# Loads of the edges' places moved from SyncE's queue to ScalarE's, in a graph network on one core

## The edit

The loads of `slot_in` are issued by ScalarE, on its own queue and with a semaphore of their own; SyncE issues two loads for each chunk in place of three and no longer waits for `slot_step`. In ScalarE's program the loads of step g stand behind the copy of step g-3's transposed records and the copy of step g-6's result, so both copies now come two pipeline steps later in its program than they did beside its loads. ScalarE reads the four chunk starts from a table, as SyncE does. TensorE no longer waits for the places, and VectorE waits for them one instruction later.

```diff
@@ load_chunks (SyncE)
                     sp.wait_ge(S("own_hot_ready"), g.back(4).done())
                     sp.sem_inc(S("sp_go"), 1)
-                    sp.wait_ge(S("slot_step"), g.back(4).done(SLOT_STEPS))
-                    sp.sem_inc(S("sp_go"), 1)
                 for u in range(U):
                     sp.dma_start(xr[:, r, u, :], rec_d[bass.ds(firsts[u], P), :]).then_inc(S(f"rec_in{r}"), 16)
                     sp.dma_start(rows[:, r, u], ids_d[1:2, bass.ds(firsts[u], P)].broadcast_to([P, P])
                                  ).then_inc(S(f"rec_in{r}"), 16)
-                    sp.dma_start(slot_in[:, r, u:u + 1], pos_d[bass.ds(firsts[u], P), :]).then_inc(S(f"rec_in{r}"), 16)
@@ bring (ScalarE)
-                g = of(4)
+                g = of(6)
...
-                g = of(1)
+                g = of(3)
...
+                g = of(0)
+                if g is not None:
+                    r = g.slot(4)
+                    firsts = four(mybir.EngineType.Activation, chunk_edge, g, LINEAR)
+                    if g.back(4).exists():
+                        act.wait_ge(S("slot_step"), g.back(4).done(SLOT_STEPS))
+                        act.sem_inc(S("act_go"), 1)
+                    for u in range(U):
+                        act.dma_start(slot_in[:, r, u:u + 1], pos_d[bass.ds(firsts[u], P), :]).then_inc(S(f"slot_in{r}"), 16)
 
             act.wait_ge(S("x_t_clear"), 1)
-            edge_pipeline(act, SUPER, 4, bring)
+            act.wait_ge(S("chunks_ready"), 1)
+            act.wait_ge(S("tail_out"), 16)
+            edge_pipeline(act, SUPER, 6, bring)
@@ bring (TensorE)
-                    pe.wait_ge(S(f"rec_in{r}"), g.uses(4, 16 * 3 * U))
+                    pe.wait_ge(S(f"rec_in{r}"), g.uses(4, 16 * 2 * U))
@@ bring (VectorE)
-                dve.wait_ge(S(f"rec_in{r}"), g.uses(4, 16 * 3 * U))
+                dve.wait_ge(S(f"rec_in{r}"), g.uses(4, 16 * 2 * U))
...
                 dve.scalar_tensor_tensor(beyond, lane_node[:, bass.ds(g.at * U, U)], lane_rest, dst_col, ALU.add, ALU.is_le
                                          ).then_inc(small, 1)
+                dve.wait_ge(S(f"slot_in{r}"), g.uses(4, 16 * U))
                 dve.tensor_tensor(to_spare, spare[:, g.slot(SLOTS) * U:(g.slot(SLOTS) + 1) * U], slot_in[:, r], ALU.subtract).then_inc(small, 1)
```

## The computation

```python
row, col = (edge_index[0], edge_index[1])
d_raw = (edge_weight / CUTOFF)[:, None]
edge_input = jnp.concatenate([x[row], x[col], edge_attr, d_raw], axis=-1)
h = jax.nn.silu(edge_input @ ew1 + eb1)
m_ij = jax.nn.silu(h @ ew2 + eb2)
agg = jax.ops.segment_sum(m_ij, row, num_segments=x.shape[0])
node_in = jnp.concatenate([x, agg], axis=-1)
upd = jax.nn.silu(node_in @ nw1 + nb1) @ nw2 + nb2
```

## Where the time went without the edit

| | |
|---|---|
| time, median of 3 | 13190.94 us |
| the profiled execution | 13184.56 us, its span 13182.9 us |
| PE, PEld busy | 58%, 46% |
| DVE, ACT, POOL busy | 44%, 36%, 47% |
| granted TensorE clock over the span | 0.644 |
| loads of places (`pos_d`) by SyncE's queue | 1660, 0.5 KB each |
| the chain that ended last, share of SyncE's queue (SPq) | 18% |

### Profiler output for the unedited kernel

How to read it: one execution, slowest core, us unless ns; L and a number is a source line. 1 busy time by engine, 2 the same in 40 slices (tenths; PEclk the granted TensorE clock), 3 DMA queues, 4 the chain that set the end, 5 groups by cost and what they waited for, 6 DMA issues and landing times.

```text
span 13182.9 us, 233718 instructions
## 1 busy us (share of the span) xinstructions
PE 7610.8 (58%) x51162; PEld 6036.2 (46%) x51163; DVE 5742.3 (44%) x26032; ACT 4694.3 (36%) x11438; POOL 6180.8 (47%) x7564
## 2 busy tenths in 40 slices
PE   1035555555558999985666666566644444444444
PEld 1024444444447888863443444344433444433343
DVE  6921111111113334345666666666654444444444
ACT  3001111111113444434444444444434444444444
POOL 0024544444446666634444444444435555555554
PEclk9986666666668999985555555555555555555555
DMA  2024444434443222212111111111121111111112
GB/s 70 0 80 74 75 73 74 75 74 74 75 75 75 71 71 71 71 35 45 37 36 35 36 36 36 35 36 36 36 23 20 20 19 19 19 19 19 20 20 21
DMA packets 1228354, 604.57 MB, mean 46 GB/s; under 512 B 857033, under 2 KB 1078268, under 8 KB 1227452
## 3 DMA queue, kind: packets, MB, share of 16 engines
q1 hardware_dynamic: 1058444, 277.96, 13.0%
q0 software_dynamic: 168976, 303.12, 9.4%
q10 hardware_dynamic: 320, 18.20, 0.4%
HBM read 465.25 MB, written 151.48 MB: 47 GB/s over the span
## 4 chain that ended last, share of the span: by engine, by line
issue 24%; another core or an unknown queue 20%; DVE 19%; SPq 18%; PE 15%; DVEq 3%; ACT 1%; DMA 0%; POOL 0%; ACTq 0%; POOLq 0%
SPq L434 5%; SPq L433 5%; SPq L436 5%; PE ps_all L908 3%; PE ps_all L918 3%; PE ps_all L935 3%; PE ps_all L932 2%; DVE acc L1173 1%; DVE arena L1397 1%; SPq L368 1%; DVE arena L1371 1%; DVE shift L1438 1%; DVE arena L1442 1%; DVEq L358 1%
## 5 line engine op out<-in xcount | busy, mean ns | idle before, releaser
L653 POOL DMA_INDIRECT arena<-table,arena x3616 | 3484.3, 964 | 3867.2 <-DVE arena L1483 2546.6
L603 POOL DMA_INDIRECT z_s<-arena x1660 | 1596.5, 962 | 1757.1 <-ACT arena L698 1296.6
L1031 PE MATMUL ps_all<-arena 128*128 128x8 bf16 (+1 forms) x10848 | 443.4, 169 | 3062.2 <-DVE arena L1474 3013.5
L1031 PEld LDWEIGHTS ps_all<-arena 128*128 128x128 bf16 x10848 | 402.8, 108 | 3198.7 <-DVE arena L1474 2992.4
L1043 PE MATMUL ps_all<-arena 128*128 128x132 f32 (+1 forms) x7232 | 1833.0, 433 | 1.8 <-DVE acc L1500 1.8
L1043 PEld LDWEIGHTS ps_all<-arena 128*128 128x128 f32 x7232 | 1628.8, 329 | 2.6 <-issue 2.6
L774 ACT ACTIVATE arena<-lanes_b,arena 128x128 bf16<-128x128 bf16 x3616 | 1152.8, 389 | 874.4 <-issue 402.8
L705 ACT ACTIVATE arena<-ps_all 18x512 f32<-18x512 f32 x415 | 243.2, 586 | 3347.2 <-PE ps_all L895 2293.8
L1248 DVE SCALAR_TENSOR_TENSOR arena<-arena,lane_rest 128x4 f32<-128x4 int32 (+1 forms) x415 | 93.5, 225 | 2780.8 <-DMA arena<-pos_d 2608.6
L895 PE MATMUL ps_all<-ident,arena 128*18 128x128 f32 x1660 | 384.3, 378 | 1557.9 <-DMA arena<-pos_d 1505.7
L1463 DVE TENSOR_TENSOR arena<-arena,ps_all 128x16 f32<-128x16 f32 (+1 forms) x904 | 147.3, 163 | 2418.9 <-remote 2384.2
(11 more groups left out here) (253 smaller groups left out, 15960.2 us busy)
## 6 DMA issues: line engine op xcount, KB each, us to landing
arena<-z_s SPq DMA_DIRECT2D x452, 264.0 KB, 2.6
arena<-ids_d SPq DMA_DIRECT2D x1660, 64.0 KB
arena<-table,arena POOLq DMA_INDIRECT x3616
arena<-rec_d SPq DMA_DIRECT2D x1660, 10.0 KB
arena<-pos_d SPq DMA_DIRECT2D x1660, 0.5 KB
z_s<-arena POOLq DMA_INDIRECT x1660
rec_d<-in_rec ACTq DMA_DIRECT2D x1, 16160.0 KB, 60.1
arena<-ids_d SPq DMA_DIRECT2D x904, 4.0 KB
```

The costliest lines, as they stand in the source:

```text
L603: pool.indirect_dma_start(z_s, bass.IndirectOffsetOnAxis(ap=slot[:, g.slot(SLOTS), u:u + 1], axis=0), z_out[:, g.slot(SLOTS), u, :], None) ...
L653: pool.indirect_dma_start(g_rows[:, r, u * step + CODE_WORDS:(u + 1) * step], None, tables[n], bass.IndirectOffsetOnAxis(ap=ids[:, r, 0, u ...
L1031: mm = pe.matmul(ps[5][:, u * 2 * heads:(u + 1) * 2 * heads], turned[:, g.slot(SLOTS), 0, u * P:(u + 1) * P], lk[:, part, :], start=(part ...
```

## Timing with the edit

The kernel now needs 1.4% less time.

The changed kernel took 13002.08 us (median of 6 runs, 12991.54 to 13017.99), the kernel before 13190.05 us beside it (13175.14 to 13196.47): ratio 0.9861, 95% interval 0.9848 to 0.9874. It is faster, by 188 us in place of the 790 forecast.

What follows compares the result with a forecast made beforehand. SyncE's issue rate bounds the bring stage: 7.7 us a step less 2.06 gives 5.6, taken as 5.8 with GpSimd's stores close; 1.9 us x 415 = 790 us saved, so 12400 us, 8 times in 10 between 12230 and 12700.

Steps and rivals of the forecast that it cites:

- the 790 forecast: Bring stage, 415 steps: 1.9 us saved a step, from 7.7 to 5.8 us, 790 us in all.
- SyncE's program as the limit: Bring stage: bound by the rate at which one queue's program can issue, not by bytes; 7.7 us a step.
- What one issue costs: SyncE in the bring stage: issues 0.51 to 0.52 us apart, so four fewer of twelve save 2.06 us a step.
- The 1.5 us beside SyncE's issues taken as fixed: SyncE's bring step: 1.5 us of start reads, waits and small gaps beside 6.2 us of issues; 5.6 us after.
- ScalarE's part: Bring stage: four issues about 2.1 us, some 4.6 us a step with copies, below SyncE's; later copies covered by slots.
- GpSimd as the next limit: Bring stage: four stores 4.74 us plus 0.7 to 1.0 us between steps, so 5.4 to 5.7 us a step.

## Looking back

### Why the prediction was wrong

**SyncE's program as the limit: right.** The claim was that the bring stage, whose loads were moved, waits for the rate at which SyncE can issue, not for bytes. After the change TensorE still idled 225.0 of 500 us before its transposes, released by SyncE's loads, and loads of ids with an eighth of the bytes left a step at 7.32 us (7.23 with all). With GpSimd's stores left out, SyncE's program alone set the step, 4.83 us.

**What one issue costs: right.** Four issues were to be worth 4 x 0.515 = 2.06 us a step. Where SyncE ran undisturbed it issued every 0.52 us, and with GpSimd's stores left out eight issues and all around them took 4.83 us a step. The Trainium skill, "DMA: Bandwidth & Descriptors", section "Issuing engines are not separate DMA queues", says that issuing from several engines at once saves only the sequencer's own time for starting the transfers. This case agrees: the bytes were the same, and SyncE's four issues of 0.52 us were what could be saved.

**The 1.5 us beside SyncE's issues taken as fixed: the step that failed.** A step of 7.7 us held twelve issues of 0.515 us and 1.5 us more. The prediction called these reads of the starts, waits and small gaps, and kept them unchanged when it wrote 5.6 us a step for SyncE. Measured after the change: 7.23 - 8 x 0.517 = 3.1 us beside the issues. About 0.7 us are reads, waits and loop (4.83 - 8 x 0.517). The rest was time in which SyncE's whole program stood still (stalls), register instructions of 0.03 us taking up to 0.72, and it grew when the loads moved. With 4.83 us for SyncE's own program after, and as an estimate 4.83 + 4 x 0.517 + 0.07 for one wait = 6.97 us before, the stalls cost 7.77 - 6.97 = 0.8 us a step before and 7.23 - 4.83 = 2.4 us after, net of what SyncE makes up behind a stall. Of 2.14 us saved a step 1.6 came back as stalls and 0.54 were left; times 415 steps that is 224 us, against 188 measured and 210 by which the stage shrank.

**The main cause.** Most of the saving was lost to stalls of SyncE's program that GpSimd's indirect stores cause. With those stores left out of the changed kernel SyncE's time beyond its usual gaps fell from 3.3 to 0.1 us a step, not one gap above 0.56 us was left, the step fell from 7.23 to 4.83 us and the kernel to 0.9028 of the kernel before (0.9861 with them). Stores cut from 528 to 64 bytes a row left the step at 7.42 us and the stalls at 3.4 us; ids loaded to 32 rows in place of 128 left 7.28 us; and with no loads of places at all the step was still 6.93 us. So it is the making of the stores, 128 rows each, not their bytes, nor the rows of SyncE's loads, nor, beyond 0.3 to 0.5 us a step, the second queue. What holds SyncE's program meanwhile, no run shows, nor whether taking the trace has a part in it.

**Why the stalls cost more after: told by the traces, not shown by a run.** Runs of stalls began over 10 times as often where stores were running within 2 us behind VectorE's start of a step as where stores ran at another moment (0.96 against 0.07 a us after, 1.79 against 0.07 before). There were fewer runs after, 0.7 a step in place of 1.0, but they lasted 6.1 us in the mean in place of 1.4. A run that begins amid a step's four stores ends about 0.9 us behind the last store of a step. Before, 45% of VectorE's steps began amid stores, with 0.57 us of them left; after, 91%, with 3.39 us left. ScalarE's copy of the result, which releases the stores, now stood behind its four issues, and the stores began 4.8 us behind VectorE's comparison in place of 2.5. This delay is not all: with no loads of places the stores began 2.5 us behind the comparison, as before the change, yet 83% of VectorE's steps began amid them, with 1.81 us left, and SyncE's time beyond its usual gaps was 2.8 us a step (1.5 before, 3.3 after). There the shorter step alone brings VectorE's next step into the stores, so a shorter step can give part of itself back, whatever shortens it. That is an argument from three traces: a wait added to GpSimd's program, which was to move the stores, did not move them, in either kernel, and so tested nothing.

**What starts a run is open.** That the large comparison does is ruled out: cut from 512 to 4 columns a lane it left 7.30 us a step and 3.3 us beyond the usual gaps. VectorE's small operations, TensorE's transposes and the landing of the loads fall at the same moment and were not told apart. The Trainium skill, "SBUF — State Buffer", section "Who interferes with whom", says that a VectorE tensor_tensor with both inputs in SBUF contends with GpSimd's reads. The trace agrees, for GpSimd: of 400 stores that overlapped the comparison in the changed kernel 118 took over 1.05 us (1.28 in the mean, where 0.96 is usual), no other store did, and none with the comparison cut. It says nothing of SyncE, and SyncE's stalls stayed.

**ScalarE's part: its time was about right, its side effect missed.** Its four issues took 1.85 us in the mean, and 2.1 was foreseen. "Its copies come later in its program, but by whole steps that the slots cover" looked at whether data would be ready, not at when the copy would release GpSimd within a step; the trace shows that moment 2.2 us later behind VectorE's start.

**GpSimd as the next limit: put too high, and not reached.** The prediction gave GpSimd 0.7 to 1.0 us between two steps' stores and so 5.4 to 5.7 us a step. In the changed kernel GpSimd's stores ran 0.96 us long, 0.30 us apart, and when the next step's result was ready the gap between steps was 0.30 us as well, so 4 x 1.26 = 5.04 us a step; 50 of 318 steps took less than 5.4 us. The lines show the last store of one step and the first of the next:

```profile
2040.45 0.96 POOL L600 DMA_INDIRECT z_s<-arena  x1 [0.30 <-issue]
2041.71 0.96 POOL L600 DMA_INDIRECT z_s<-arena  x1 [0.30 <-issue]
```

The stage as a whole, at 7.23 us a step, never came near it.

### What to carry to other kernels

An engine that only issues DMAs can be slow in ways that its issues do not show: look at how long its register instructions take, beside the spacing of the issues, before taking the time between issues as a fixed cost. Before moving issues to another engine, follow what that engine's next instruction releases and at which moment of the step; a copy put behind four issues came 2 us later here and moved everything that hangs on it. Ask too what a shorter step alone brings together: work that ended just ahead of the next step now overlaps it. GpSimd's indirect stores cost more here than their own time on GpSimd, 2.4 us of 7.23 a step in SyncE's program. Smaller ones brought nothing; whether fewer would, no run shows.

### What the runs showed of the hardware

- SyncE's program, register instructions included, stood still for about 0.7 us at a time (gaps of 0.60 to 0.82 us, 4.3 a step in the changed kernel) while GpSimd issued indirect stores, and never with them left out (373 steps). Such long register instructions came again in the attention layers, beside GpSimd's indirect loads (364 over 0.5 us), and not in the stage between, without indirect DMAs.
- A run of stalls that began amid a step's four stores ended 0.87 to 0.89 us behind the last store of a step, in the median, before and after.
- ScalarE's program showed it seldom: from each of its 1380 issues from 1000 to 3500 us in the changed kernel to the next instruction passed 0.376 us in the mean, against a median of 0.369; 32 of its register instructions in the bring stage took over 0.5 us, and none before the change.
- A store of GpSimd that overlapped VectorE's comparison of 512 columns took 1.28 us in place of 0.96 in 118 of 400 cases; with 4 columns none took over 1.05 us.
- Back to back, GpSimd's indirect stores of 128 rows started every 1.26 us (0.96 long, 0.30 between), across steps too.
- Neither 64 bytes a row in place of 528 in the stores, nor 64 in place of 512 in the loads, nor 32 rows in place of 128 changed the step by more than about 0.2 us.
- With the stalls gone the granted TensorE clock was 0.85 from 2000 to 2500 us, where the changed kernel had 0.70: TensorE was busy 334 of 500 us in place of 265.
